# A chain of two grouped convolutions and two mixtures: each sample of x split by one 128x2048 operation per engine, placed ahead of the first convolution's low halves

**Profiler page.** One profiled execution on the slowest core, in us unless ns is written; L12 is line 12 of the kernel. 1 busy time (PEld: TensorE's weight loads), 2 busy tenths in 40 slices (PEclk: granted clock), 3 DMA queues, 4 the chain that ended last, 5 costly groups with the idle time before them and its releaser, 6 DMA issues.

```text
span 707.2 us, 27842 instructions
## 1 busy us (share of the span) xinstructions
PE 642.4 (91%) x12676; PEld 308.5 (44%) x12676; DVE 544.8 (77%) x845; ACT 552.4 (78%) x673; POOL 18.0 (3%) x66
## 2 busy tenths in 40 slices
PE   3346578999999999999999999999999999999996
PEld 2116233444444444444454444444444444444442
DVE  5862764898888888888887888888888888787841
ACT  3433435888888888988998888888888888999676
POOL 0000000000000000000000000000000000000000
PEclk9999977999999999999999999999999999999999
DMA  8566332456465565566666555555555666444412
GB/s 344 173 98 108 81 95 68 127 164 170 139 182 163 175 175 165 171 180 182 181 176 178 131 164 163 158 169 166 173 171 165 178 181 181 121 121 121 122 62 120
DMA packets 48773, 108.92 MB, mean 154 GB/s; under 512 B 5520, under 2 KB 38544, under 8 KB 40464
## 3 DMA queue, kind: packets, MB, share of 16 engines
q1 hardware_dynamic: 48656, 107.14, 53.7%
HBM read 37.92 MB, written 33.55 MB: 101 GB/s over the span
## 4 chain that ended last, share of the span: by engine, by line
PE 55%; DVE 21%; ACT 12%; DMA 7%; SPq 3%; issue 1%; ACTq 0%; DVEq 0%
PE bank L612 31%; DVE x_half L405 9%; PE bank L627 8%; PE bank L682 8%; ACT x_half L296 7%; DMA conv_in<-x_half 6%; PE bank L667 5%; DVE mix_in L412 4%; DVE conv_in L412 3%; SPq L237 3%; ACT mix_in L309 2%; ACT y_out L316 1%; DVE mats L467 1%; PE bank L730 1%; DMA x_in<-in_x 1%
## 5 line engine op out<-in xcount | busy, mean ns | idle before, releaser
L612 PE MATMUL bank<-conv_in,toep_half 128*32 128x512 f16 x6144 | 363.9, 385 | 11.6 <-DMA conv_in<-x_half 7.9
L612 PEld LDWEIGHTS bank<-conv_in,toep_half 128*32 128x32 f16 x6144 | 163.7, 97 | 197.0 <-issue 36.0
L412 DVE SCALAR_TENSOR_TENSOR mix_in<-bank,mix_in 128x512 f16<-128x512 f32 x256 | 174.1, 688 | 85.1 <-ACT mix_in L309 84.9
L309 ACT ACTIVATE mix_in<-bank 128x512 f16<-128x512 f32 x256 | 149.7, 599 | 103.6 <-PE bank L612 59.6
L296 ACT ACTIVATE x_half<-x_in,scale 128x512 f16<-128x512 f32 x128 | 175.9, 1382 | 5.0 <-DVE scale L400 4.1
L405 DVE SCALAR_TENSOR_TENSOR x_half<-x_in,scale,x_half 128x512 f16<-128x512 f32 x128 | 179.2, 1401 | 0.1
L316 ACT ACTIVATE y_out<-bank,bias,y_scale 128x512 f32<-128x512 f32 x128 | 167.5, 1542 | 1.7
L412 DVE SCALAR_TENSOR_TENSOR conv_in<-bank,conv_in 128x512 f16<-128x512 f32 x128 | 82.4, 686 | 35.0 <-ACT conv_in L309 35.0
L627 PE MATMUL bank<-conv_in,toep_half 64*32 64x512 f16 x3072 | 95.5, 378 | 0.0
L667 PE MATMUL bank<-mix_in,mats 128*32 128x512 f16 x1536 | 88.5, 379 | 3.2 <-DVE mix_in L412 3.2
L682 PE MATMUL bank<-mix_in,mats 128*32 128x512 f16 x1536 | 89.0, 379 | 0.0
(11 more groups left out here) (122 smaller groups left out, 130.6 us busy)
## 6 DMA issues: line engine op xcount, KB each, us to landing
x_in<-in_x SPq DMA_DIRECT2D x32, 1024.0 KB, 8.7
conv_in<-x_half SPq DMA_DIRECT2D x256, 128.0 KB, 3.6
out<-y_out SPq DMA_DIRECT2D x32, 1024.0 KB, 5.7
toep<-in_toep SPq DMA_DIRECT2D x2, 768.0 KB, 8.3
experts<-in_experts SPq DMA_DIRECT2D x2, 512.0 KB, 10.7
expert_rows<-in_expert_rows SPq DMA_DIRECT2D x2, 512.0 KB, 11.3
y_out<-rows_high SPq DMA_DIRECT2D x16, 64.0 KB
y_out<-rows_low SPq DMA_DIRECT2D x16, 64.0 KB
```

The costliest lines, as they stand in the source:

```text
L309: nc.scalar.activation(dst, bank[:], ACT.Copy, scale=DOWN).then_inc(high[k], 1)
L412: nc.vector.scalar_tensor_tensor(half(LO), bank[:], DOWN, half(HI), ALU.mult, ALU.subtract).then_inc(split[k], 1)
L612: last = nc.tensor.matmul(CONV[q][CG * g:CG * (g + 1), :], toep_half[l][:, w, g, m, CG * q:CG * (q + 1)], of[:, g, x, m:m + N], start=star ...
```

**Timings so far.**

- time, median of 3 runs: 708.92 us (707.55 to 711.74)
- the profiled execution's own time: 709.1 us
- its span: 707.2 us
- TensorE matmuls (PE): 642.4 us busy, 91% of the span
- ScalarE (ACT): 552.4 us, 78%
- VectorE (DVE): 544.8 us, 77%
- high halves of x, L296, ACT: 128 of 128x512, 1382 ns each
- low halves of x, L405, DVE: 128 of 128x512, 1401 ns each
- low halves of mix_in, L412, DVE: 256 of 128x512, 688 ns each
- results into y_out, L316, ACT: 128 of 128x512, 1542 ns each

**Computes.**

```python
def conv_step(x, c, weight, c_weight, bias):        # steps 0 and 2
    out = lax.conv_general_dilated(x, weight, window_strides=(1,), padding=[(4, 4)],
                                   dimension_numbers=('NCH', 'OIH', 'NCH'), feature_group_count=4)   # 9 taps
    return x + out + (c @ c_weight.T)[:, :, None] + bias[None, :, None]

def mix_step(x, c, W0, b0, W1, b1, W2, b2, weight, bias_k):   # steps 1 and 3
    h = gelu(c @ W0 + b0)
    h = gelu(h @ W1 + b1)
    att = softmax(h @ W2 + b2)                      # 8 experts
    agg_w = jnp.einsum('bk,koi->boi', att, weight[..., 0])
    return x + jnp.einsum('boi,bih->boh', agg_w, x) + (att @ bias_k)[:, :, None]

x = conv_step(x, ...); x = mix_step(x, ...); x = conv_step(x, ...); x = mix_step(x, ...)
```

**Patch.** ScalarE's and VectorE's splits of x become one operation of 128x2048 for each sample. ScalarE's stands behind the evacuations of the second convolution, VectorE's behind the low halves of conv_in and in front of the low halves of the first convolution's result. The semaphores then count samples and not pieces, and the moves of x wait for the whole sample.

```diff
             def load_x(b):
                 if b >= XB:
-                    sp.wait_ge(x_split, PH * (b - XB + 1))
+                    sp.wait_ge(x_split, b - XB + 1)
...
             def move_x(b):
                 s = b % 2
                 if b >= 2:
                     sp.wait_ge(product[0], PH * (b - 1))
+                sp.wait_ge(x_split, b + 1)
                 for ph in range(2):
-                    sp.wait_ge(x_split, PH * b + 2 * ph + 2)
...
-            def high_x(b, q):
+            def high_x(b):
                 s = b % 2
-                if q == 0:
-                    act.wait_ge(x_scale_ready, b + 1)
-                    if b >= 2:
-                        act.wait_ge(x_moved[s], 16 * MOVES * (b // 2))
-                nc.scalar.activation(x_half[s][:, q, HI, :], x_in[b % XB][:].rearrange("c (n p) -> c p n", p=PH)[:, q, :],
-                                     ACT.Copy, scale=scale[:, b:b + 1]).then_inc(x_high, 1)
+                act.wait_ge(x_scale_ready, b + 1)
+                if b >= 2:
+                    act.wait_ge(x_moved[s], 16 * MOVES * (b // 2))
+                nc.scalar.activation(x_half[s][:, :, HI, :], x_in[b % XB][:].rearrange("c (n p) -> c p n", p=PH), ACT.Copy, scale=scale[:, b:b + 1]).then_inc(x_high, 1)
...
                 for place, q in enumerate(ORDER):
                     if c1 is not None:
                         evacuate(2, c1, place, mix1_in[:, q, HI, :], CONV[q])
-                    if i + 2 < NB:
-                        high_x(i + 2, place)
+                if i + 2 < NB:
+                    high_x(i + 2)
...
-            def low_x(b, q):
+            def low_x(b):
                 s = b % 2
-                dve.wait_ge(x_high, PH * b + q + 1)
-                nc.vector.scalar_tensor_tensor(x_half[s][:, q, LO, :],
-                                               x_in[b % XB][:].rearrange("c (n p) -> c p n", p=PH)[:, q, :],
-                                               scale[:, b:b + 1], x_half[s][:, q, HI, :], ALU.mult, ALU.subtract
+                dve.wait_ge(x_high, b + 1)
+                nc.vector.scalar_tensor_tensor(x_half[s][:, :, LO, :], x_in[b % XB][:].rearrange("c (n p) -> c p n", p=PH),
+                                               scale[:, b:b + 1], x_half[s][:, :, HI, :], ALU.mult, ALU.subtract
                                                ).then_inc(x_split, 1)
...
                         lower(1, m0, h, lambda half: conv1_in[:, h, half, 1:N + 1], MIX[h])
                         if h == 0:
                             pad(m0)
-                for place, q in enumerate(ORDER):
-                    if c0 is not None:
+                if i + 1 < NB:
+                    low_x(i + 1)
+                if c0 is not None:
+                    for place, q in enumerate(ORDER):
                         lower(0, c0, place, lambda half: mix0_in[:, q, half, :], CONV[q])
-                    if i + 1 < NB:
-                        low_x(i + 1, place)
```

More of the change, by code:

```diff
@@ L343, in _ @@
             nc.scalar.activation(rows_high[0][:], expert_rows[0][:], ACT.Copy, scale=wscale[:, 1:2]).then_inc(rows_high_ready, 1)
-            for q in range(PH):
-                high_x(0, q)
+            high_x(0)
             sizes_of_toep(1)
@@ L352, in _ @@
                 high_mats(0, jj)
-            for q in range(PH):
-                high_x(1, q)
+            high_x(1)
             for i in range(TURNS):
@@ L523, in _ @@
             split_rows(0)
-            for q in range(PH):
-                low_x(0, q)
+            low_x(0)
             largest_x(1)
```

**After the run.** Run time went up by 8.1%.

| | before | after |
|---|---|---|
| time, median | 708.42 us (707.55 to 711.74, 4 runs) | 765.96 us (763.74 to 767.96, 4 runs) |
| span of the profiled execution | 707.2 us | 765.9 us |
| PE busy | 642.4 us, 91% | 650.6 us, 85% |
| ACT busy | 552.4 us, 78% | 523.1 us, 68% |
| DVE busy | 544.8 us, 77% | 508.4 us, 66% |

The kernel became slower: the ratio to before is 1.0805, with a 95% interval of 1.078 to 1.0829. The loop starts at the same time in both, and 30 turns of 1.96 us more are 58.7 us, which is the whole difference of the spans. Both split operations became cheaper, and ScalarE and VectorE are less busy; the time went into waiting.

What follows compares the result with a forecast made beforehand. TensorE, busy without a gap at 18.68 us a turn, was the bound; 11.65 us plus splits of 5.1 and 5.0 make a round of about 21.8 us, 3.1 more in about 30 turns: 95 us, so 803 us, range 772 to 834.

Steps and rivals of the forecast that it cites:

- The place of the operations as the cause: In the loop: both splits of x now stand whole inside a loop of waits, before interleaved with bank handoffs; round about 21.8 us.
- The same moment as the releaser: At the second convolution's start: it cannot overwrite its first bank before the first mix_in low half, about 0.7 us, is made.
- The moves of x landed in time: Before the first convolution: the moves of x start later, but their data still land before the delayed first convolution.
- The size of the two splits: ScalarE's high and VectorE's low half of x in the round: taken as 5.1 and 5.0 us.
- The rest of the round: Second convolution, last evacuation, conv_in operations and first mix_in low half: 11.65 us without both splits.
- The turn before: One loop turn of the kernel before, TensorE busy without a gap: 383.68 to 402.36 us, 18.68 us.
- The other side: One 2048-wide split at the maximum's pace, 2.27 us: loop 16.2 us, time about 706 us; within 0.5% had chance 0.03.

**Why the direction was right and the size wrong.**

The kernel became slower because both whole splits of x entered one loop of waits with the second convolution. The order of the loop is: second convolution, ScalarE's last evacuation, whole high half of x, conv_in high and low halves, whole low half of x, first low half of mix_in, and only then the bank that the second convolution overwrites is free. It takes 20.84 us in the round that was followed (20.87 us in the mean), and TensorE needs 18.67 us for its work. With all of this kept and only the low half's read of x made contiguous (which puts the low halves at the wrong positions), the operation fell from 4.2 to 2.34 us, TensorE's waits for that low half of mix_in all but ended, and the kernel fell from 766.0 to 698.7 us: that is the number that shows the cause.

**The place of the operations as the cause: right.** With pieces of 512 put back to back at the same places the kernel took 804.0 us, so undoing the width doesn't bring the time back. With only ScalarE's half cut into pieces and interleaved again it took 733.3 us, with only VectorE's 728.2 us, so both halves are in the loop. What is left in the second of these is another wait, for the moves of x.

**The same moment as the releaser: right.** The prediction said that the second convolution would wait for the first low half of mix_in; TensorE waited there in 29 turns, 53.7 us in all. The moves of x landed in time, as it said: 1.0 us of waits for them in the loop.

**The size of the two splits: wrong, and this is the step that failed.** The prediction took "5.1 and 5.0" us for the high and the low half and so a round of 21.8 us, 3.1 us above TensorE's. Between 200 and 600 us they measured 4.97 and 4.21 us in the mean. The low half alone is 0.8 us of the miss. Its 5.0 us were set between 4.5 us, four pieces of 128x512 at their median in the first 130 us, and about 6.2 us for pieces that collide with other engines. But at its new place it hardly meets the convolutions (their matmuls run during 2 to 20% of its time): it runs beside the second mixture and then beside a TensorE that stands still, since the very wait that it causes stops the convolution. Four pieces at that place took 4.43 us in the mean, so the place is worth 0.6 of the 0.8 us and the width 0.2 us. In the kernel before, pieces with convolution matmuls during over 80% of their time took 1.50 us in the mean, those with under 20% 1.27 us (200 to 600 us). Where the wide low half was put behind the low halves of mix_in, so that it ran mostly beside the second convolution, its mean was 5.15 us; where TensorE read its convolution inputs from column 0 of rows of 528 elements, it took 4.11 us. For the high half, 5.1 us was near 4.97 us by two errors that cancel: four pieces at its place took 5.47 us, and the width gave 0.5 us back. That both splits in pieces at the new places took 804.0 us, and the forecast was 803 us, is in part luck, as about 0.9 us of the 22.25 us of that round is the low clock, for which the forecast had no term.

**Smaller terms.** The rest of the round, the second convolution with the operations and handoffs between it and the splits, was taken as 11.65 us, and that was right: in the round that was followed it is 20.84 - 5.17 - 4.02 = 11.65 us. With the recorded mean durations of the splits 0.2 us less is left for it, since each of the two operations overlaps the next one on its engine by about 0.1 us. The turn before was taken as 18.68 us from one undisturbed turn, while the mean of 30 was 18.91 us, since TensorE waited now and then for the moves; that is 0.2 us a turn, or 7 us. The forecast had no term for TensorE's clock, which fell behind four of the waits and cost 1.3 to 1.7 us each time, 0.2 us a turn. Two roundings count for little: 30 turns of 3.1 us are 93 us and not 95, and four pieces of 1.214 us are 4.9 and not 4.8. The account of a round: 21.75 - 0.79 (low) - 0.13 (high) - 0.17 (overlap, the remainder) + 0.21 (clock) = 20.87 us; less 18.91 is 1.96 us, and 30 of them are 59 us, against 57.5 us measured and 95 us forecast.

**The other side.** The prediction's way to no change was a wide operation at the pace of the maximum over x, 2.27 us, and it doubted that because the stride of 4 stays. For VectorE's operation that was right both ways: with the stride it is 4.2 us, without it 2.34 us. ScalarE's was not tried without the stride. The Trainium skill, page SBUF — State Buffer, section "Door 1: The DMA port swizzle (why `[64,N]` ≈ `[32,N]`)", says that consecutive accesses within a 16-byte line run at full bandwidth and that each crossing to a new line costs. A stride of four float32 elements puts every element on a line of its own, and the runs agree: 4.2 us against 2.34 us for the same 2048 elements.

**What to carry to other kernels.**

When two engines pass work through a few banks, ask of every operation that is moved or merged whether it now stands whole inside the loop that frees a bank; add up that loop, and compare it with the bounding engine's turn, since only the excess costs. Price an operation at the place where it will run and not by its mean elsewhere: what the other engines do beside it, the stall that it causes included, changed the same split from 4.2 to 5.15 us. And before a large strided operation is merged, moved or cut, look at its stride: with VectorE's read contiguous the kernel took 698.7 us, less than in any order tried with the stride, though that kernel's results are wrong and a layout that allows the contiguous read was not built.

**What the runs showed of the hardware.**

- ScalarE and VectorE slow down beside TensorE's convolution reads, though they share no tile with them. The wide high half took 5.17 us at the median beside the first mixture and the first convolution, 4.02 us where TensorE stood still during half of it (with VectorE's low half behind the low halves of mix_in), and 4.18 us with the convolutions' reads made to start at column 0 of rows of 528 elements. The wide low half took 4.21 us in the mean of the changed kernel and 5.15 us where it ran mostly beside the second convolution. The Trainium skill, page SBUF — State Buffer, section "SBUF: two separate sides", states that of the engines only those on the shared port pair contend and that "PE, ACT, and DVE's dedicated pair never wait on anyone." The run with those reads differs: ScalarE's unchanged instruction lost 1.0 us at the median when only TensorE's reads and the rows that they read changed. The measurement decides here; what inside the memory does it is open.
- TensorE's matmuls behind a wait ran partly at the lower clock in four turns of 30 of the changed kernel, after waits of 2.37 to 2.47 us; two other waits of that length (2.37 and 2.47 us) left them at 2.79 us, and so did all of its waits up to 2.10 us. With both splits in pieces at the same places it was 15 turns of 27, after waits of 2.07 to 3.40 us, and the other twelve waits were 2.07 to 2.91 us long. With VectorE's low half behind the low halves of mix_in it was all 29 turns, after waits of 3.33 to 4.64 us. So the length of the one wait doesn't decide it alone; in the changed kernel and in the one with pieces each fall cost 1.3 to 1.7 us on top of the wait.
- Four operations in a row cost more than one of four times the width: 5.47 against 4.97 us on ScalarE and 4.43 against 4.21 us on VectorE, the means between 200 and 600 us at the same places in the order.
